# Router weights spread once per chunk, with expert features interleaved over the blocks

**Profile.** How to read it: one execution, slowest core, us unless ns; L and a number is a source line. 1 busy time by engine, 2 the same in 40 slices (tenths; PEclk the granted TensorE clock), 3 DMA queues, 4 the chain that set the end, 5 groups by cost and what they waited for, 6 DMA issues and landing times. The chain is left out here.

```text
span 726.6 us, 11672 instructions
## 1 busy us (share of the span) xinstructions
PE 702.7 (97%) x4128; PEld 576.0 (79%) x4128; DVE 453.4 (62%) x1294; ACT 247.4 (34%) x530; POOL 105.4 (15%) x219
## 2 busy tenths in 40 slices
PE   4999999999999998999999999999999999999998
PEld 2677868788786887898998998877887878778677
DVE  5775665755656344877877777757556665755543
ACT  4433232323323213444444443433233232332320
POOL 1101010000104401322222222100001000010000
PEclk9999999999999989999999999999999999999999
DMA  6460000000000200000000000000000000000001
GB/s 232 141 202 2 1 0 0 0 0 0 0 0 5 84 0 1 2 1 1 1 2 0 2 1 1 1 0 2 30 1 30 29 0 29 0 29 0 29 1 58
DMA packets 16488, 16.69 MB, mean 23 GB/s; under 512 B 1712, under 2 KB 15936, under 8 KB 16448
## 3 DMA queue, kind: packets, MB, share of 16 engines
q1 hardware_dynamic: 14640, 13.78, 6.0%
q10 hardware_dynamic: 1808, 2.41, 1.0%
HBM read 11.99 MB, written 4.19 MB: 22 GB/s over the span
## 5 line engine op out<-in xcount | busy, mean ns | idle before, releaser
L476 DVE TENSOR_TENSOR moe_gu<-moe_sg,s 128x512 f32<-128x512 f32 x96 | 65.8, 685 | 116.3 <-PE s L575 116.2
L575 PE MATMUL s<-xt_hi,gu_hi 128*128 128x512 f32 x384 | 127.5, 413 | 0.8 <-PEq L791 0.8
L575 PE MATMUL s<-xt_lo,gu_hi 128*128 128x512 f32 x384 | 121.0, 396 | 0.0
L575 PE MATMUL s<-xt_hi,gu_lo 128*128 128x512 f32 x384 | 120.7, 395 | 0.0
L601 PE MATMUL q<-dn_hi,moe_h_hi 128*128 128x256 f32 x384 | 111.4, 290 | 0.0
L601 PE MATMUL q<-dn_hi,moe_h_lo 128*128 128x256 f32 x384 | 107.9, 281 | 0.0
L601 PE MATMUL q<-dn_lo,moe_h_hi 128*128 128x256 f32 x384 | 107.8, 281 | 0.0
L406 ACT ACTIVATE moe_h_hi<-moe_hid 128x512 fp32r<-128x512 f32 x96 | 60.4, 629 | 127.4 <-DVE moe_hid L482 127.4
L402 ACT ACTIVATE moe_sg<-s 128x512 f32<-128x512 f32 x96 | 56.5, 588 | 94.7 <-PE s L575 94.7
L575 PEld LDWEIGHTS s<-xt_hi,gu_lo 128*128 128x128 f32 x384 | 72.3, 188 | 17.6
L575 PEld LDWEIGHTS s<-xt_lo,gu_hi 128*128 128x128 f32 x384 | 72.3, 188 | 17.1
(11 more groups left out here) (146 smaller groups left out, 1140.6 us busy)
## 6 DMA issues: line engine op xcount, KB each, us to landing
x<-in_x SPq DMA_DIRECT2D x8, 512.0 KB, 3.5
out<-x SPq DMA_DIRECT2D x7, 512.0 KB, 2.9
moe_raw_gu<-in_wq SPq DMA_DIRECT2D x3, 512.0 KB, 7.6
moe_raw_gu<-in_proj SPq DMA_DIRECT2D x3, 512.0 KB, 5.1
moe_raw_gu<-in_w_gate ACTq DMA_DIRECT2D x2, 384.0 KB, 5.1
moe_raw_gu<-in_w_up ACTq DMA_DIRECT2D x2, 384.0 KB, 6.6
moe_raw_dn<-in_w_down ACTq DMA_DIRECT2D x1, 768.0 KB, 9.1
wq<-in_wq SPq DMA_DIRECT2D x1, 512.0 KB, 3.9
```

The lines of the kernel that those rows point to most:

```text
L476: nc.vector.tensor_tensor(gu[:, fb % 2, :], sg[:, fb % 2, :], up_ps[fb % 2], ALU.mult).then_inc(gu_done, 1)
L575: last = nc.tensor.matmul(out, w[a][:, k, block_of], b[:, par, k, :], start=i == 0, stop=i == len(terms) - 1)
```

**Timings so far.**

| | before |
|---|---|
| median of 3 executions | 726.73 us (725.14 to 728.7) |
| span of the profiled execution | 726.6 us |
| TensorE busy | 702.7 us (97%) |
| VectorE busy | 453.4 us (62%) |
| ScalarE busy | 247.4 us (34%) |
| GpSimd busy | 105.4 us (15%) |
| the spread (L591): matmuls, busy | 96, 47.4 us |

**Reference program.**

```python
def moe_forward(x, w_gate_router, w_gate_proj, w_up_proj, w_down_proj):   # E = 8 experts, F = 96 features each
    E = w_gate_router.shape[0]
    scores = jnp.einsum('bsd,ed->bse', x, w_gate_router)
    topk_scores, topk_idx = jax.lax.top_k(scores, TOP_K)
    topk_probs = jax.nn.softmax(topk_scores, axis=-1)
    weights = jnp.sum(topk_probs[..., None] * jax.nn.one_hot(topk_idx, E, dtype=x.dtype), axis=-2)
    gate = jnp.einsum('bsd,efd->bsef', x, w_gate_proj)
    up = jnp.einsum('bsd,efd->bsef', x, w_up_proj)
    hidden = jax.nn.silu(gate) * up
    out = jnp.einsum('bsef,edf,bse->bsd', hidden, w_down_proj, weights)
    return out
...
x = x + 0.5 * _L0_ffn_ref(_layernorm(x, axis=-1), ...)     # moe_forward
x = x + _L0_attn_ref(_layernorm(x, axis=-1), ...)
x = x + 0.5 * _L0_ffn_ref(_layernorm(x, axis=-1), ...)
```

**Patch.** The features of the experts are put in another order, on the host: block b holds features 16b to 16b+15 of each of the eight experts, rather than 128 features in a row of one or two experts. The matrix `sel` is then the same for every block, and the spread is made once per chunk, after the gate and up products of block 0. All six `weigh` steps of the chunk read the same bank. In block 3 the wait for the copied logits moves ahead of the up product.

```diff
-            raw_sel = sb("raw_sel", [2 * E, FB, P], BF16)
+            raw_sel = sb("raw_sel", [2 * E, P], BF16)
...
             def weigh(c, fb):
                 n = c * FB + fb
-                dve.wait_ge(wb_made, n + 1)
+                dve.wait_ge(wb_made, c + 1)
                 dve.wait_ge(gu_done, n + 1)
                 nc.vector.tensor_tensor(hid[:, fb % 2, :], gu[:, fb % 2, :], wb_ps, ALU.mult).then_inc(hid_done, 1)
...
-            def weight(c, par, fb):
-                need(pe, hid_done, c * FB + fb)
-                if fb == 0:
-                    pe.wait_ge(prep.wt_done, c + 1)
-                nc.tensor.matmul(wb_ps, sel[:, fb, :], wt[:, par, :], start=True, stop=True).then_inc(wb_made, 1)
+            def weight(c, par):
+                need(pe, hid_done, c * FB)
+                pe.wait_ge(prep.wt_done, c + 1)
+                nc.tensor.matmul(wb_ps, sel[:, :], wt[:, par, :], start=True, stop=True).then_inc(wb_made, 1)
...
             def hidden(c, par, fb):
                 gate(c, par, fb)
                 up(c, par, fb)
-                weight(c, par, fb)
+                if fb == 0:
+                    weight(c, par)
...
                 if not (first and load is not None):
                     hidden(c, par, 1)
-                else:
-                    weight(c, par, 1)
...
                 gate(c, par, 3)
-                up(c, par, 3)
                 if not last:
                     pe.wait_ge(prep.lg_t_done, c + 2)
-                weight(c, par, 3)
+                up(c, par, 3)
                 if not last:
                     prep.logits_by_token(pe, c + 1, misc_ps, waited=True)
...
-    experts = np.arange(F) // FE
-    sel = (experts[None, :] == (np.arange(2 * E) % E)[:, None]).astype(np.float32)
+    share = P // E
+    sel = (np.arange(P)[None, :] // share == (np.arange(2 * E) % E)[:, None]).astype(np.float32)
+
+    def blocks(w):
+        return w.reshape(E, FB, share, D).transpose(1, 0, 2, 3).reshape(F, D)
+
...
-        "w_gate": g["L0_ffn_w_gate_proj"].reshape(F, D).T,
-        "w_up": g["L0_ffn_w_up_proj"].reshape(F, D).T,
-        "w_down": g["L0_ffn_w_down_proj"].transpose(0, 2, 1).reshape(F, D),
+        "w_gate": blocks(g["L0_ffn_w_gate_proj"]).T,
+        "w_up": blocks(g["L0_ffn_w_up_proj"]).T,
+        "w_down": blocks(g["L0_ffn_w_down_proj"].transpose(0, 2, 1)),
```

More of the change, by code:

```diff
@@ L387, in _ @@
                 act.dma_start(iota[:, :], load["iota"]).then_inc(small_in, 16)
-                act.dma_start(raw_sel[:, :, :], load["sel"]).then_inc(small_in, 16)
+                act.dma_start(raw_sel[:, :], load["sel"]).then_inc(small_in, 16)
                 act.dma_start(raw_dn[:, :, :], load["w_down"]).then_inc(dn_in, 16)
@@ L443, in _ @@
                 act.wait_ge(small_in, 16 * 2)
-                nc.scalar.activation(sel[:, :, :], raw_sel[:, :, :], ACT.Copy).then_inc(sel_done, 1)
+                nc.scalar.activation(sel[:, :], raw_sel[:, :], ACT.Copy).then_inc(sel_done, 1)
                 prep.logits_out(act, 0, misc_ps)
@@ L655, in _ @@
                 pe.wait_ge(sel_done, 1)
-                weight(0, 0, 0)
+                weight(0, 0)
             chunk(0, 0, True, False)
@@ L1213, in build @@
             "ident": sb("ident", [P, P]),
-            "sel": sb("sel", [2 * E, FB, P], F32R),
+            "sel": sb("sel", [2 * E, P], F32R),
             "iota": sb("iota", [P, CT * E]),
@@ L1287 @@
         "mask_b": np.triu(np.full((P, P), MASKED, np.float32), 1).astype(bf16),
-        "sel": sel.reshape(2 * E, FB, P).astype(bf16),
+        "sel": sel.astype(bf16),
         "iota": np.tile(np.arange(E, dtype=np.float32), (P, CT)),
```

**Forecast.** The prediction took TensorE's gapless queue to set the pace in the expert stages: 726.7 us, less 38 us for removed spreads, plus 2 us of waiting for routing, gives about 690.5 us, range 684 to 699 us.

**Outcome.** The edit saved 5.6% of the run time.

The changed kernel takes 686.34 us (median of 4 executions, 685.59 to 687.2), beside 726.77 us before (also of 4, one more than in the table above). The ratio is 0.944, with a 95% interval from 0.941 to 0.947: 40.4 us less.

A forecast was written before the change was run, and what follows sets the result against it.

The forecast's parts named there:

- The price is the displacement in the queue: TensorE's queue: a spread costs 0.50 + 0.09 = 0.59 us, or 0.35 to 0.5 us ahead of logits or small transposes.
- A chunk in steady running: Expert stages: about 2.5 us leave each chunk with five of six spreads gone; fourteen such chunks give 35 us.
- The routing of the next chunk: Vector engine's multiply to GpSimd's last step, then TensorE: slack nearly gone, waiting may give back 2 us in all.
- TensorE would come 1.5 us nearer to GpSimd's last step: Next chunk's routing: taking out three spreads draws TensorE about 1.5 us nearer, against 1.7 us between GpSimd's end and TensorE.
- the wait of 0.1 to 0.2 us in each chunk: TensorE at the next chunk's routing: 0.1 to 0.2 us of waiting allowed per chunk, 2 us in all.
- The first chunk of each expert stage: Where loads and layer norm are waited for: some 1.5 us saved each, bringing the 35 us to 38 us.
- The wait for the copied logits: Now ahead of the up product: it has the gate product's 1.4 us to hide in.

**Why the prediction was right.**

The main cause of the 40.4 us: 80 of 96 spreading matmuls (16 rows of router weights times a 0/1 matrix) are gone from the queue of TensorE, which was busy 97% of the time and in the expert stages went from one matmul to the next almost without a gap. With the spread for every block put back, and the features left in the new order, the kernel took 726.6 us beside 726.5 us of the kernel before on the same chip. With the waits of the spreads put back and not the spreads, it took 688.6 us beside 686.3 us. So it was the matmuls themselves, not the hand-over between VectorE and TensorE, nor the order of the features. The moved wait for the copied logits had no run of its own; no trace shows time in it, before or after.

The forecast was 690.5 us, within 684 to 699; 686.3 us was measured. Its steps, one by one:

- *The price is the displacement in the queue, about 0.59 us for a spread and 0.35 to 0.5 us ahead of another narrow operation.* Right in kind and nearly in size: 0.59 us was measured where the spread stood between products, 0.61 ahead of the down products, 0.51 to 0.53 ahead of the logits and the weights' transposes, and 0.27 ahead of the small transposes. Their own operand has 16 rows, so the change of rows stays there: in the changed kernel the weight loads now stand idle 0.37 us ahead of them. The 0.49 us that the trace gives as the length of one spread, times 80, is 39 us and would have come close to the result by chance: that length counts neither the slower pair after a spread nor the operations that pay for the change of rows anyway.
- *A chunk in steady running saves 2.5 us, fourteen of them 35 us.* Right: the fourteen saved 35.5 us. Twelve went from 31.25 to 28.68 us on average, 2.57 us each. The last chunk of the second stage saved 2.7 us, that of the first only 1.9 us: TensorE waited 1.2 us there for the low part of the hidden values, a wait that the forecast did not have.
- *The routing of the next chunk gives some 2 us back.* This is the term that was mis-sized most. That TensorE would come 1.5 us nearer to GpSimd's last step was right: from 1.71 to 0.27 us between that step and TensorE's matmul, and the load of the matmul's weights now starts 0.05 to 0.07 us behind GpSimd. But the wait of 0.1 to 0.2 us in each chunk did not come: 0.67 us in the very first chunk, 0.21 us in the first of the second stage, none in the others. That it came out just even was luck: by these figures GpSimd would have set the pace there, had TensorE come a tenth of a microsecond nearer.
- *The first chunk of each expert stage saves some 1.5 us, 3 us for the two.* Near in the sum, wrong in the parts. The second stage's saved 2.1 us. The very first chunk saved only 0.3 us up to its last transposes, in an execution in which four of its pairs of products ran at half the clock and lost 1.6 us; without that it would be some 1.9 us.
- *The wait for the copied logits, now ahead of the up product, is hidden by the gate product.* Right: it does not appear among TensorE's waits.

The clock was not in the forecast. Of the 41.2 us between the two profiled executions, 1.7 us are its doing: 3.3 us that only the kernel before lost to a spell at half the clock, less 1.6 us that only the changed one lost. At full clock on both sides the change is worth 39.6 us, beside the 36 us (38 less 2) that were forecast.

What the forecast took as given, that a small matmul costs 0.59 us where half a pair of products costs 0.23, has its reason in the rows. With the matrix and the weights padded with zeros to 128 rows, and still one spread for every block, the kernel took 699.1 us. The spread then took 0.23 us of the queue; 80 of them are 18.8 us more than the changed kernel has, and the 16 that both have save about 0.36 us each, 5.8 us: 13.0 us, and 12.8 us were measured. So of the 39.6 us at full clock about 19 are the streaming of 80 matmuls and about 21 the change of rows around them. The Trainium skill, TensorEngine Tiling (Array Packing), section Key Properties, says that changing the tiling mode drains TensorE. The trace agrees in so far as the weight loads stood idle 0.37 us ahead of each 16-row load and not ahead of the same load with 128 rows; that the two stand in different modes no view here shows.

**What to carry to other kernels.**

When one engine has no gaps, price a small instruction by what its neighbours' starts show with and without it, not by its record: here 0.59 us against the 0.23 us that the same columns cost among their like. The matmul of 16 rows between matmuls of 128 paid for the change of rows, so first ask whether the data can be laid out so that it is needed once for several blocks (686.3 us here), and if not, try its operands padded with zero rows (699.1 us, beside 726.6 us with 16 rows). And look at the slack of the side chain first: here 1.7 us of slack stood against 1.4 us that were taken away, and the whole gain could be kept, though hardly any slack is left for the next such change.

**What the runs showed of the hardware.**

Fewer rows made a matmul dearer: 16 rows by 512 columns held up TensorE's queue for 0.59 us, 128 rows by 512 for 0.23 us; no run has a number of rows between. Few output columns did not do that: in the changed kernel the logits (128 rows, 16 output columns) begin 0.23 us after the product ahead of them, and the four of them take 0.93 us, as four products do.

Within one kernel the executions differ by TensorE's granted clock, in steps. Spans of the kernel before lie at 723.2 to 723.6 us where the mean granted clock was 1.000, and go up to 729.5 us where it was 0.991; the changed kernel has 683.8 us at 1.000 and 685.4 us at 0.998. At a clock of 1.000 on both sides the change is worth 39.6 us. In the profiled executions the falls stand at two places. The windows of the changed kernel (stretch, its length, busy us of PE, PEld, DVE, ACT and POOL, then the granted clock, the DMA share and GB/s) around its first chunk and the preparation of attention:

```profile
20.00:40.00 20.00, 17.06 (x73) 12.43 (x72) 13.76 (x53) 9.05 (x19) 3.36 (x10) 0.91 0.52 161
240.00:270.00 30.00, 26.90 (x188) 24.90 (x186) 14.85 (x45) 8.51 (x20) 4.13 (x8) 1.00 0.00 1
```

and those of the kernel before:

```profile
20.00:40.00 20.00, 18.19 (x80) 12.50 (x79) 14.62 (x52) 9.33 (x19) 3.99 (x12) 1.00 0.55 164
255.00:270.00 15.00, 15.00 (x64) 12.45 (x64) 8.24 (x25) 2.53 (x7) 1.22 (x2) 0.77 0.00 0
```

In the changed kernel the clock was at its lower level, 1.2 GHz, after TensorE had waited three times within 5 us in the first chunk (0.67, 0.77 and 1.50 us); four pairs of products then began 0.85 to 0.93 us apart instead of 0.47, 1.6 us in all. In the kernel before, a second spread stood in the last of these waits and the clock stayed at 2.4 GHz there; but it fell in the preparation of attention, after 18 of 24 matmuls of a single column, and cost 3.3 us, 2.7 of them in the folding of two weight matrices behind these. The 3.3 us by which attention and its preparation became shorter are therefore the clock of that one execution. Of the five profiled executions, those of the two kernels without the second spread in the first chunk have the fall there, those of the three kernels with it do not; but two of the four executions of the changed kernel had a mean of 1.000 all the same. No run changed only this, so why the clock fell at one place and not at the other is open.
